# Causal masks of the single-head maxima added by TensorE in place of VectorE

**Profile.** One profiled execution on the slowest core, in us unless ns is written; L12 is line 12 of the kernel. 1 busy time (PEld: TensorE's weight loads), 2 busy tenths in 40 slices (PEclk: granted clock), 3 DMA queues, 4 the chain that ended last, 5 costly groups with the idle time before them and its releaser, 6 DMA issues.

```text
span 1077.1 us, 22705 instructions
## 1 busy us (share of the span) xinstructions
PE 1050.7 (98%) x8224; PEld 782.5 (73%) x8224; DVE 769.8 (71%) x1987; ACT 504.7 (47%) x917; POOL 131.0 (12%) x231
## 2 busy tenths in 40 slices
PE   6999999999999999999989999999999999999996
PEld 5787666666666666666648888878887888878885
DVE  5667779999999999999725556476554756554444
ACT  4131128888888888888564312323132231322220
POOL 2541321000000003013110010000100001000001
PEclk9999999999999999999999999999999999999999
DMA  6776576667644467455042000111001200001001
GB/s 239 248 256 183 163 201 150 150 157 178 150 83 82 91 159 153 88 121 130 12 157 79 19 1 1 59 59 40 1 12 48 88 10 1 1 1 40 0 0 39
DMA packets 60313, 98.23 MB, mean 91 GB/s; under 512 B 9536, under 2 KB 26432, under 8 KB 60224
## 3 DMA queue, kind: packets, MB, share of 16 engines
q1 hardware_dynamic: 60224, 97.02, 33.7%
HBM read 58.46 MB, written 38.01 MB: 90 GB/s over the span
## 4 chain that ended last, share of the span: by engine, by line
PE 93%; DVE 4%; ACT 1%; issue 1%; DMA 1%; SPq 0%; POOLq 0%; POOL 0%; DVEq 0%; ACTq 0%
PE psum L1301 57%; PE psum L1413 15%; PE psum L1376 11%; PE psum L1360 5%; PE psum L1388 3%; PE psum L1344 1%; ACT probs L855 1%; PE psum L1519 1%; DMA x_raw<-xT 1%; DVE res L1198 1%; DVE x_lo L962 0%; DVE psum L1010 0%; DVE stats L1126 0%; DVE res L1288 0%; DVE row_max L1012 0%
## 5 line engine op out<-in xcount | busy, mean ns | idle before, releaser
L855 ACT ACTIVATE probs<-psum 128x512 f32<-128x512 f32 x576 | 303.4, 598 | 68.9 <-PE psum L1388 33.1
L1010 DVE CUSTOM_DVE_ANT_0 psum<-psum,later 128x128 f32<-128x128 f32 (+3 forms) x512 | 234.2, 521 | 16.0 <-PE psum L1344 12.9
L1376 PE MATMUL psum<-q_st,k_st 50*128 50x512 f32 (+3 forms) x768 | 219.9, 387 | 4.8 <-ACT probs L855 4.0
L1360 PE MATMUL psum<-k_st,q_st 48*128 48x512 f32 (+1 forms) x720 | 201.1, 389 | 0.0
L1376 PEld LDWEIGHTS psum<-q_st,k_st 50*128 50x128 f32 x768 | 124.4, 186 | 79.3 <-ACT probs L855 74.1
L1413 PE MATMUL psum<-probs,v_pair 128*32 128x256 f32 (+1 forms) x2816 | 179.1, 349 | 0.3 <-DVE row_max L1012 0.3
L1181 DVE TENSOR_TENSOR hid<-psum,hid 128x512 f32<-128x512 f32 x56 | 38.7, 690 | 152.7 <-PE psum L1301 152.6
L1012 DVE TENSOR_REDUCE row_max<-psum 128x1 f32<-128x512 f32 x240 | 147.5, 674 | 0.0
L912 ACT ACTIVATE hid<-psum 128x512 f32<-128x512 f32 x56 | 33.5, 598 | 208.0 <-PE psum L1301 190.1
L1388 PE MATMUL psum<-hide_q,pick 64*128 64x64 bf16 (+1 forms) x1024 | 121.0, 209 | 0.0
L1360 PEld LDWEIGHTS psum<-k_st,q_st 48*128 48x128 f32 x720 | 110.4, 186 | 1.2 <-DVE row_max L1010 1.2
(11 more groups left out here) (122 smaller groups left out, 1636.5 us busy)
## 6 DMA issues: line engine op xcount, KB each, us to landing
qk_parts<-rot_hi SPq DMA_DIRECT2D x32, 512.0 KB, 5.3
q_st<-qk_parts SPq DMA_DIRECT2D x64, 192.0 KB, 5.2
k_st<-qk_parts SPq DMA_DIRECT2D x64, 192.0 KB, 5.8
qk_parts<-rot_lo SPq DMA_DIRECT2D x16, 512.0 KB, 6.0
attn_raw<-o_sb SPq DMA_DIRECT2D x64, 128.0 KB, 2.5
q_st<-m_turn SPq DMA_DIRECT2D x256, 2.0 KB
res<-x SPq DMA_DIRECT2D x4, 1024.0 KB, 6.0
recip<-sum_recip SPq DMA_DIRECT2D x16, 256.0 KB
```

What stands on the lines that cost most here:

```text
L855: nc.scalar.activation(probs[:, n, :], st_ps[n % ST_RING], ACT.Exp, scale=SCALE)\
L1010: return nc.vector.tensor_tensor_reduce(src, src, later[:, BLK - w:], 1.0, 2 * MASKED, ALU.add, ALU.max, to)
L1360: mm = nc.tensor.matmul(to[:, at:at + w], q_st[s][rows, qb * P:(qb + 1) * P], k_st[s][rows, c * BLK:c * BLK + w], start=True, stop=True)
L1376: mm = nc.tensor.matmul(to[h], k_st[s][rows, kb * P:(kb + 1) * P], q_st[s][rows, q0 * P:(q0 + blocks) * P], start=True, stop=not cut)
```

**Starting point.**

| what | value |
|---|---|
| time, median of 3 (lowest to highest) | 1078.21 us (1078.05 to 1082.35) |
| profiled execution: its time, its span | 1078.91 us, 1077.1 us |
| PE / PEld busy, share of the span | 98% / 73% |
| DVE / ACT busy, share of the span | 71% / 47% |
| masked maxima on DVE (L1010), x512 | 234.2 us, 521 ns each |
| plain maxima on DVE (L1012), x240 | 147.5 us, 674 ns each |
| mask matmuls of the units (L1388), x1024 | 121.0 us, 209 ns each |
| chain that ended last | PE 93%, DVE 4% |

**Reference program.**

```python
xq, xk = rotary(x @ wq.T), rotary(x @ wk.T)           # (B, T, 32, 16)
scores = einsum('bqhd,bkhd->bhqk', xq, xk) * hd ** -0.5
scores = where(causal, scores, -1e30)
probs  = softmax(scores)
x = layernorm(x + einsum('bhqk,bkhd->bqhd', probs, x @ wv.T).reshape(B, T, C) @ wo.T)
nx = x * rsqrt(mean(x ** 2) + 1e-5) * ln_w
x = layernorm(x + (silu(nx @ gate_w.T) * (nx @ up_w.T)) @ down_w.T)
```

**Change tried.** Each masked maxima bank now gets its mask by two more matmuls, `hide_keys` (128 and 64 columns), in the row tile of the maxima scores, and DVE then takes a plain `tensor_reduce` of each. The mask matmuls of a maxima bank are issued behind those of the unit beside it. `MAX_BESIDE` is put in another order: the bank of unit 1, the only one without a mask, and of units 2, 4 and 5 is unmasked; units 0 and 3 have one masked bank, and units 6, 7 and 8 two masked parts each. The mask tile is rebuilt to serve both kinds. In a step that is 16 masked maxima and 32 more matmuls.

```diff
-MAX_BESIDE = (((3, 0),), ((1, 0), (5, 1)), ((4, 0),), ((5, 0),), ((0, 0), (6, 1)), ((7, 1),), ((2, 0), (4, 1)),
-              ((7, 0),), ((6, 0),))
+MAX_BESIDE = (((3, 0),), ((7, 0),), ((4, 0),), ((7, 1),), ((5, 0),), ((6, 0),), ((1, 0), (5, 1)),
+              ((2, 0), (4, 1)), ((0, 0), (6, 1)))
...
-        hide_q = fixed("hide_q", [P, HALF_P + P], BF16)
+        hide = fixed("hide", [P, 3 * HALF_P], BF16)
+        hide_keys_of, hide_queries_of = (hide[:, 0:P], hide[:, 0:HALF_P]), (hide[:, P:], hide[:, HALF_P:])
...
                 for k, (qb, c) in enumerate(MAX_BESIDE[n // 2]):
                     at, w = max_columns(n // 2, k), max_width(qb, c)
-                    ins = maximum_of(src[:, at:at + w], w, c == qb // 4, own[:, c, h, qb:qb + 1])
+                    ins = nc.vector.tensor_reduce(own[:, c, h, qb:qb + 1], src[:, at:at + w], AX.X, ALU.max)
...
                 mm = nc.tensor.matmul(to[:, at:at + w], q_st[s][rows, qb * P:(qb + 1) * P],
-                                      k_st[s][rows, c * BLK:c * BLK + w], start=True, stop=True)
-                if at + w == BLK:
+                                      k_st[s][rows, c * BLK:c * BLK + w], start=True, stop=not cut)
+                if last and not cut:
+                    mm.then_inc(max_scores, 1)
+
+            def hide_keys(t, n, k):
+
+                h, (qb, c), at = 1 - n % 2, MAX_BESIDE[n // 2][k], max_columns(n // 2, k)
+                to = max_ps[((t - LEAD_STEPS) * UNITS + n) % MAX_BANKS]
+                rows, end = slice(h * HALF_P, (h + 1) * HALF_P), at + max_width(qb, c)
+                for half, w in enumerate((P, HALF_P)):
+                    mm = nc.tensor.matmul(to[:, end - w:end], pick[rows, half, :], hide_keys_of[half][rows, :],
+                                          start=False, stop=half == 1)
+                if k == len(MAX_BESIDE[n // 2]) - 1:
                     mm.then_inc(max_scores, 1)
...
-                    if maxima:
-                        for k in range(part, len(MAX_BESIDE[own]) if last else part + 1):
-                            max_scores_beside(t + 2, 2 * own + heads[0], k)
+                    beside = range(part, len(MAX_BESIDE[own]) if last else part + 1) if maxima else ()
+                    for k in beside:
+                        qb, c = MAX_BESIDE[own][k]
+                        max_scores_beside(t + 2, 2 * own + heads[0], k)
+                        if c == qb // 4 and k != beside[-1]:
+                            hide_keys(t + 2, 2 * own + heads[0], k)
                     if cut:
...
+                    if maxima and c == qb // 4:
+                        hide_keys(t + 2, 2 * own + heads[0], k)
```

More of the change, by code:

```diff
@@ L649, in _ @@
             make(nc.gpsimd.memset(later[:], 0.0))
-            make(nc.gpsimd.memset(hide_q[:], 0.0))
+            make(nc.gpsimd.memset(hide[:], 0.0))
             pool.wait_ge(small_made, 3)
@@ L666, in _ @@
                 make(nc.gpsimd.affine_select(
-                    out=hide_q[own, 0:HALF_P], in_=hide_q[own, 0:HALF_P], compare_op=ALU.is_ge, fill=MASKED,
+                    out=hide[own, 0:P], in_=hide[own, 0:P], compare_op=ALU.is_ge, fill=MASKED,
+                    base=0, pattern=[[-1, P]], channel_multiplier=1))
+                make(nc.gpsimd.affine_select(
+                    out=hide[own, P:], in_=hide[own, P:], compare_op=ALU.is_ge, fill=MASKED,
                     base=0, pattern=[[1, HALF_P]], channel_multiplier=-1))
-                make(nc.gpsimd.affine_select(
-                    out=hide_q[own, HALF_P:], in_=hide_q[own, HALF_P:], compare_op=ALU.is_ge, fill=MASKED,
-                    base=-HALF_P, pattern=[[1, P]], channel_multiplier=-1))
             def values_of(t, j):
@@ L1358, in max_scores_beside @@
                 (qb, c), at = MAX_BESIDE[n // 2][k], max_columns(n // 2, k)
-                w = max_width(qb, c)
+                w, cut, last = max_width(qb, c), c == qb // 4, k == len(MAX_BESIDE[n // 2]) - 1
                 mm = nc.tensor.matmul(to[:, at:at + w], q_st[s][rows, qb * P:(qb + 1) * P],
-                                      k_st[s][rows, c * BLK:c * BLK + w], start=True, stop=True)
-                if at + w == BLK:
+                                      k_st[s][rows, c * BLK:c * BLK + w], start=True, stop=not cut)
[9 more added lines that the diff above has]
+                if k == len(MAX_BESIDE[n // 2]) - 1:
                     mm.then_inc(max_scores, 1)
@@ L1379, in st_scores_of @@
                             mm.then_inc(st_scores, 1)
-                    if maxima:
-                        for k in range(part, len(MAX_BESIDE[own]) if last else part + 1):
-                            max_scores_beside(t + 2, 2 * own + heads[0], k)
+                    beside = range(part, len(MAX_BESIDE[own]) if last else part + 1) if maxima else ()
[4 more added lines that the diff above has]
+                            hide_keys(t + 2, 2 * own + heads[0], k)
                     if cut:
-                        for half, (cols, of) in enumerate(((slice(0, HALF_P), slice(0, HALF_P)),
-                                                           (slice(0, P), slice(HALF_P, HALF_P + P)))):
+                        for half, cols in enumerate((slice(0, HALF_P), slice(0, P))):
                             for h in heads:
                                 rows = slice(h * HALF_P, (h + 1) * HALF_P)
-                                mm = nc.tensor.matmul(to[h][:, cols], pick[rows, half, :], hide_q[rows, of],
+                                mm = nc.tensor.matmul(to[h][:, cols], pick[rows, half, :], hide_queries_of[half][rows, :],
                                                       start=False, stop=half == 1)
```

**Predicted.** The stage was to become bound by TensorE alone: 12.1 - 0.3 + 0.9, about 12.7 us a step, 12.45 likeliest with drains filled. That is 0.3 us more a step, 9 to 10 us in all: 1087 us, between 1062 and 1101.

**After the run.** The edit cost 3.6% of the run time.

| | before | changed |
|---|---|---|
| median | 1078.22 us (1078.0 to 1082.4, 6 runs) | 1116.60 us (1114.7 to 1121.7, 6 runs) |
| ratio | | 1.0359, 95% interval 1.0344 to 1.0374 |
| profiled execution: time, span | 1078.91, 1077.1 us | 1116.39, 1114.6 us |
| one step of the stage, by the chain of waits | 12.17 us | 13.43 us |

The loss is 38.4 us, and 1.26 us in each of 30 steps is 37.8 us: nearly all of it arises in the stage with both kinds of scores.

A forecast was written before the change was run, and what follows sets the result against it.

The forecast's parts named there:

- two deductions: In a step's sum: 0.3 us off for waits TensorE could give back, then 12.7 to 12.45 us for masks filling drains.
- That the relief of VectorE would be worth little: Stage with masked maxima: VectorE's work shrinks 0.6 to 0.8 us a step, but TensorE's waits return under 0.3 us.
- the 11.4 forecast for VectorE's work alone: Masked maxima made plain save at least 0.04 us each, 16 a step; VectorE alone would want about 11.4 us.
- That a mask behind a unit's own mask would mostly overlap: TensorE's mask matmuls: ten a step overlap at 0.03 us each, six alone pay about 0.1; 0.9 us a step.
- the bound of 1.8 us for masks paid in full: TensorE, each step: 16 masks without overlap, two weight loads taking 0.11 us together, cost 1.8 us.
- The way to the other side: VectorE paces the stage, masks fill TensorE's hidden hold-ups: step 11.7 us, near 1065 us; faster by over 0.5%: 0.30.

**Why the prediction missed.**

The direction and the engine were right, the size was not: forecast 1087 us (1062 to 1101), measured 1116.60. The loss in a step was put at about 0.3 us and came out at 1.28 us (38.4 us over 30 steps). Of the 0.95 us between them, half is a price of the masks that was too low, the other half two deductions of which next to nothing came.

**The main cause** of the measured outcome is that TensorE paced this stage as much as VectorE did, and that each of the 480 causal masks moved to it (16 in each of 30 steps) costs it 0.084 us on top of its other work. With the mask matmuls alone left out of the changed kernel it took 1076.2 us; with them 1116.6. So the masks are 40.4 us, and all else in the change, the relief of VectorE and the new order of the banks, gains only about 2 us.

**That the relief of VectorE would be worth little**, as TensorE hardly waited for it: this held. VectorE was busy 79.59 of 80 us, which looks like the limit, and the masked maxima did get cheaper (70.50 us of 80 at a longer step). But TensorE's loads waited only 0.9 us in 240 for VectorE, and with the masks taken off both engines the step went from 12.17 to 12.10 us, not to the 11.4 forecast for VectorE's work alone (11.5 us by its busy time in that kernel).

**That a mask behind a unit's own mask would mostly overlap, at 0.03 us against 0.1 us for one that stands alone, 0.9 us a step in all**: this is the step that failed first. All 16 cost 40.4/30 = 1.35 us a step. With only the ten behind a unit's mask on TensorE the kernel took 1098.8 us, which makes 0.075 us each, and leaves 0.099 us for each of the six others. The stand-alone figure came out; the ten cost 0.075 us in place of 0.03, and that is the whole 0.45 us by which the price was too low. The chain of waits shows it in place: the stretch of three units (5 to 7 of the step's 18) that holds two masks, both behind a unit's mask, grew from 1.15 to 1.33 us. The loads of that stretch show where the time goes. Timeline of TensorE's weight loads in the kernel without these masks, then in the changed one (`hide,pick` are masks: of the units in L1413 and L1405, of the maxima in L1375; `k_st,q_st` are maxima scores, `q_st,k_st` the units):

```profile
306.33 0.11 PEld L1413 LDWEIGHTS psum<-hide,pick 64*128 64x128 bf16 x2
306.38 0.19 PEld L1372 LDWEIGHTS psum<-k_st,q_st 48*128 48x128 f32 x1
306.72 0.11 PEld L1413 LDWEIGHTS psum<-hide,pick 64*128 64x128 bf16 x2 [0.15 <-issue]
306.91 0.48 PEld L1440 LDWEIGHTS psum<-probs,v_pair 128*32 128x32 f32 x20
```

```profile
309.05 0.11 PEld L1405 LDWEIGHTS psum<-hide,pick 64*128 64x128 bf16 x2
309.10 0.19 PEld L1364 LDWEIGHTS psum<-k_st,q_st 48*128 48x128 f32 x1
309.19 0.11 PEld L1375 LDWEIGHTS psum<-hide,pick 64*128 64x128 bf16 x2
309.26 0.19 PEld L1391 LDWEIGHTS psum<-q_st,k_st 50*128 50x128 f32 x1
309.44 0.11 PEld L1375 LDWEIGHTS psum<-hide,pick 64*128 64x128 bf16 x2
309.61 0.11 PEld L1405 LDWEIGHTS psum<-hide,pick 64*128 64x128 bf16 x2
309.80 0.27 PEld L1432 LDWEIGHTS psum<-probs,v_pair 128*32 128x32 f32 x12
```

Ahead of the last unit of the stretch, the units' masks go in at 306.33 and 309.05. Without masks of the maxima the values' loads follow 0.58 us later, with two pairs of them 0.75 us later, though the 0.15 us without a load ahead of the last unit's mask is gone. With only 16 columns in each mask matmul the same stretch still took 1.31 us. So the columns of these two masks cost next to nothing there; what is paid is the rest of a mask, some 0.08 us for its two matmuls with their weight loads. Alternating the four mask matmuls between the row tiles left the whole kernel at 1117.4 us. Why that rest isn't hidden behind the work of the other row tile is not shown.

**What the cost is made of**: with 16 columns in each mask matmul instead of 64 or 128 the kernel took 1105.9 us, so 62 of the 84 ns don't depend on the columns. The Trainium skill ("TensorE: Matmul & The Clock Gate", section "Back-to-back issue gap") has, for the isolated gap of one matmul, a floor of about 25 ns up to 64 columns and N/2.4 + 2.5 ns above; an estimate from that page is 25 + 56 = 81 ns a mask in full and 50 ns at 16 columns. The runs measured 84 ns and 62 ns. The same section says that this formula under-counts at small N where each matmul has its own weight load, as here, and has about 81 ns for each such pair at 128 columns; two pairs, of 128 and 64 columns, cost 84 ns together in these runs, so the measured price is below that figure. Whether the remainder is the weight load or the issue stays open, as cutting the weights of these matmuls from 128 to 64 columns brought another effect in (1453.4 us).

**What was taken off the sum**: 0.3 us a step for waits that TensorE could give back, and 0.25 us more for masks that would fill drains before the values. This failed too, and weighs as much as the first step, about 0.5 us a step. Without the masks the kernel gave back only 0.07 us a step, not 0.3, and the masks cost 1.35 us with whatever drains they filled: 1.35 - 0.07 = 1.28 us a step. Two mask loads in 0.11 us, times 16, had been the bound of 1.8 us for masks paid in full; the 1.35 us measured lie about halfway between it and the 0.9 chosen.

**The way to the other side**, hold-ups of TensorE hidden in its modelled busy time, was not there: it gave 1065 us, and even with the masks of these maxima on neither engine the fastest run took 1074.4 us.

**The new order of the banks** was not priced. Alone, with the masks on VectorE, it costs about 3 us (1082.0 us, ratio 1.0023, interval 1.0009 to 1.0037), and TensorE then waits 4.9 us in 240 for VectorE. Without the masks on either engine the same order gave 1076.2 us, so the order doesn't hurt TensorE itself. It also means that the relief of VectorE made good a loss of the order's: with the new order kept, it is worth about 5 us, not 2.

**What to carry to other kernels.**

Two engines can both be 99% busy in a stage; then taking work off one gives next to nothing (about 2 us of 1078 here), and what is added to the other is paid. Ask which of them the other's waits name: here TensorE waited 0.9 us in 240 for VectorE, which pointed to a gain of 1 us in 240, 1.4 us over the 365 us of the stage; about 2 us were measured, with an interval of 1.1 to 3.7. That reading holds for the order of work in which the trace was taken: with the banks reordered the wait was 4.9 us. And a short matmul in the other row tile is not free because that tile is: price it by what such matmuls add to the step (here 31 ns for a matmul of 16 columns with its load, 42 ns on average for 64 and 128), and give a discount for overlap only where a row shows it.

**What the runs showed of the hardware that was not expected.**

- With the weights of the maxima's mask matmuls cut from 128 to the 64 columns that aren't zero, between scores with 128-column weights, the kernel took 1453.4 us. Over 30 steps that is 11.2 us a step more, 24.6 us for 13.4. In a part of the stage where the clock was full, such a mask cost 0.26 to 0.31 us, in place of 0.07 to 0.09 us in the same stretches with full weights. The loads of those weights had 28.1 us of idle time ahead of them in 250 us (in part at the lower clock); the loads of the masks' full weights had 1.1 us in 240. The Trainium skill ("TensorEngine Tiling (Array Packing)", section "Key Properties") says that a change of the tiling mode drains TensorE; the trace fits that, with these idle times, but no run separates such a drain from another cost of the narrower weights.
- In the same kernel the granted clock stood at 0.60 to 0.71 over most of the stage, a mix of full stretches (1.00 at 338 to 346 us) and stretches at half, 1.2 GHz (0.50 at 300 to 305 us), where the changed kernel had 1.00. TensorE had run the projections nearly without a break at 1.00; the clock was at 0.50 from 170 to 200 us, soon after the stage began at 156 us, and back at 0.99 from 900 to 950 us, as the stage ended. The clock alone doesn't explain the step: 13.4 / 0.64 is 20.9 us, and 24.6 were measured. Sixteen masks at some 0.29 us would make the step about 16.7 us at the full clock, an estimate from the rows above; the rest would be the lower clock's. TensorE counts as busy 80.00 of 80 us all the while, so its busy share shows neither.
- A mask of 192 columns and one of 32 differ by 22 ns, though 160 columns at 2.4 GHz would be 67 ns: these short matmuls are mostly bound by something other than their columns, which may be their weight loads or their issue.
